# Layer 0 scatter-adds into two copies of the node sums instead of four

## The edit

The constant `ACCS` goes from 4 to 2. With it scatter `j` waits for scatter `j - 2` and not `j - 4`; the copies 2 and 3 of both layers are gone, and so are 12 of the 18 zeroing transfers in setup; node stage 1 loads two copies per step and leaves out the addition at line 525. In edge stage 0 SyncE zeroes copy 1 of layer 1 as it did, in the same places, so the other two hunks change nothing for these inputs.

```diff
-ACCS = 4
+ACCS = 2
@@ edge_phase, SyncE
-                            for copy in ((1,), () if x_window else (2, 3))[b]:
-                                zero_part(sp, k, 1, copy, part)
+                            if b == 0:
+                                zero_part(sp, k, 1, 1, part)
@@
-                    sp.wait_ge(k.zeroed[1], 16 * (ZERO_PARTS + 1 if x_window else ZEROINGS))
+                    sp.wait_ge(k.zeroed[1], 16 * ZEROINGS)
```

## The computation

```python
edge_index = jnp.stack([src, dst])
h = jnp.maximum(_layernorm(x, axis=-1), 0.0)
x = x + _L0_gnn_ref(h, edge_attr_3, edge_attr_64, ..., edge_index)
h = jnp.maximum(_layernorm(x, axis=-1), 0.0)
x = x + _L1_gnn_ref(h, node_vec1, src, dst, edge_attr_4, edge_attr_64, ...)
return x

# inside layer 0 (layer 1 has the same shape)
src, dst = (edge_index[0], edge_index[1])
xs, xv = s[dst], v[dst]                          # gather by node
...                                              # tp: message of each edge
agg = jax.ops.segment_sum(tp, src, num_segments=N) / DENOM
out_s = agg[:, :96] @ W_out_s + skip_s
out_v = jnp.einsum('nmi,mk->nki', agg[:, 96:].reshape(N, 128, 3), W_out_v) + skip_v
fs, gate = silu(out_s[:, :64]), sigmoid(out_s[:, 64:96])
```

## Baseline

| what | value |
|---|---|
| median of 3 runs | 6120.44 us (6119.97 to 6121.27) |
| the profiled execution's own time | 6126.05 us |
| its span in the trace | 6124.2 us |
| busy share of the span | PE 84%, VectorE 70%, GpSimd 70%, ScalarE 48% |
| first and last scatter of edge stage 0 begin at | 347.9 us and 3573.0 us |
| TensorE busy in 500 to 3500 us, granted clock | 2933.8 us of 3000, 1.00 |
| first load of node stage 1 into `acc` tiles | 3582.1 us |
| VectorE, ScalarE, TensorE busy in 3580 to 3860 us | 101.7, 69.5, 95.2 us of 280 |
| zeroing of layer 0's copies on GpSimd's queue | 18 transfers of 812.5 KB |

### One profiled run, no edit

How to read it: one execution, slowest core, us unless ns; L and a number is a source line. 1 busy time by engine, 2 the same in 40 slices (tenths; PEclk the granted TensorE clock), 3 DMA queues, 4 the chain that set the end, 5 groups by cost and what they waited for, 6 DMA issues and landing times. The chain is left out here.

```text
span 6124.2 us, 167124 instructions
## 1 busy us (share of the span) xinstructions
PE 5123.3 (84%) x54616; PEld 4229.5 (69%) x54616; DVE 4266.9 (70%) x10027; ACT 2935.4 (48%) x8897; POOL 4280.5 (70%) x3229
## 2 busy tenths in 40 slices
PE   2799999999999999999999923588888888888870
PEld 1488888888888888888888812366666666666660
DVE  5277878787877777787878723476676666666662
ACT  0277777777777777777777612222222222222220
POOL 0068888888888888888888820377777777777760
PEclk9999999999999999999999955699999999999995
DMA  4267667676766677677767633344444444444432
GB/s 172 73 130 126 122 115 122 115 121 116 121 116 120 117 118 119 118 119 117 120 116 121 109 96 119 87 101 100 101 101 101 101 101 101 100 101 101 101 94 116
DMA packets 666101, 683.23 MB, mean 112 GB/s; under 512 B 213072, under 2 KB 596600, under 8 KB 666048
## 3 DMA queue, kind: packets, MB, share of 16 engines
q0 software_dynamic: 309856, 303.73, 33.3%
q1 hardware_dynamic: 328392, 353.31, 20.0%
q10 hardware_dynamic: 27800, 25.60, 1.3%
HBM read 457.00 MB, written 225.31 MB: 111 GB/s over the span
## 5 line engine op out<-in xcount | busy, mean ns | idle before, releaser
L990 POOL DMA_INDIRECT acc<-e_outs,e_slot x1600 | 2737.3, 1711 | 810.8 <-issue 612.7
L1025 POOL DMA_INDIRECT e_xg<-table,e_idx x1600 | 1531.9, 957 | 854.1 <-issue 513.3
L1047 PE MATMUL psum<-fc,e_hid 64*125 64x224 f32 x3200 | 821.1, 377 | 75.2 <-ACT e_hid L1272 68.5
L1122 PE MATMUL psum<-e_mapped,e_same 125*125 125x194 f32 x3200 | 739.0, 352 | 12.7 <-DVE e_mapped L1476 5.8
L1312 ACT ACTIVATE e_mapped<-psum 125x448 f32<-125x448 f32 x800 | 435.5, 544 | 545.6 <-PE psum L1110 545.6
L1047 PEld LDWEIGHTS psum<-fc,e_hid 64*125 64x125 f32 x3200 | 530.1, 184 | 224.0 <-issue 217.2
L1122 PEld LDWEIGHTS psum<-e_mapped,e_same 125*125 125x125 f32 x3200 | 498.7, 186 | 242.4 <-issue 193.3
L1388 ACT ACTIVATE e_agg_sb<-psum 128x480 f32<-128x480 f32 x200 | 114.2, 571 | 1133.6 <-PE psum L1213 1089.5
L1568 DVE TENSOR_TENSOR e_msg<-e_xg,psum 125x1024 f32<-125x1024 f32 x200 | 244.2, 1221 | 589.4 <-DMA e_xg<-table,e_idx 304.5
L1053 PE MATMUL psum<-e_xw,e_hot 64*125 64x160 f32 x3200 | 649.9, 323 | 0.0
L1096 PE MATMUL psum<-ident,e_msg 125*128 125x125 f32 (+1 forms) x4800 | 646.7, 270 | 0.0
(11 more groups left out here) (166 smaller groups left out, 10393.9 us busy)
## 6 DMA issues: line engine op xcount, KB each, us to landing
e_ef<-in_ef SPq DMA_DIRECT2D x400, 250.0 KB
e_keyrow<-in_src_row SPq DMA_DIRECT2D x200, 500.0 KB
e_row_of<-in_dst_row SPq DMA_DIRECT2D x400, 125.0 KB
nodes_acc<-acc SPq DMA_DIRECT2D x60, 468.8 KB
acc<-e_outs,e_slot POOLq DMA_INDIRECT x1600, 3.7
e_xg<-table,e_idx POOLq DMA_INDIRECT x1600
acc<-e_win_outs SPq DMA_DIRECT2D x200, 96.0 KB
e_xw<-table SPq DMA_DIRECT2D x400, 40.0 KB
```

The lines of the kernel that those rows point to most:

```text
L990: pool.indirect_dma_start(k.acc[layer][j % ACCS], bass.IndirectOffsetOnAxis(ap=slot[b][:, j:j + 1], axis=0), outs[b][:, j, :], None, compu ...
L1025: pool.indirect_dma_start(xg[b][:, j, :], None, k.table[layer], bass.IndirectOffsetOnAxis(ap=idx_in[b][:, j:j + 1], axis=0)).then_inc(gath ...
L1047: return nc.tensor.matmul(w_ps[q % 2][0:P, j * WCOLS:(j + 1) * WCOLS], hid[b][half:half + 64, cols:cols + P], fc2[half:half + 64, 0:WCOLS] ...
L1122: ins = nc.tensor.matmul(sums_ps[0:P, j * SUMS:(j + 1) * SUMS], same[b][:, 2 * q + j, :], row, start=True, stop=True)
```

## Expected

GpSimd's 1600 scatters were taken to pace edge stage 0. From 6120 us, 95 us for late landings were added, 85 for node stage 1 and 5 for zeroing subtracted, giving 6125 us; range 6035 to 6270.

## Timing with the edit

Run time went up by 10.8%.

The kernel takes 6781.44 us (median of 4 runs, 6771.75 to 6787.63) against 6120.85 us before, a ratio of 1.1077 (95% interval 1.1057 to 1.1096). The forecast was 6125 us, with a range up to 6270.

What follows compares the result with a forecast made beforehand.

Steps and rivals of the forecast that it cites:

- GpSimd sets the pace of edge stage 0, and what a scatter waits longer is lost for good: Edge stage 0: GpSimd's 1600 scatters start every 2.016 us with steady 0.30 us idle, so any longer wait adds time.
- The landing counts from the start of the instruction: Edge stage 0: the 3.7 us median landing runs from scatter start, read from the first scatter, 347.89 to 351.72 us.
- From landing to next start it is 0.2 us: Edge stage 0: estimated time from landing to next start, letting the median scatter just make the 4.03 us.
- 649 of 1600 land just in the idle time before the scatter that would wait for them, and perhaps one in ten later still: Edge stage 0: the upper part of the landings misses the 4.03 us, costing 0.06 us a scatter on average.
- The sum of the loss, 95 us: Edge stage 0: 0.06 us a scatter on average from landings that come too late, 95 us in all.
- The savings, 90 us: Node stage 1 saves 85 us by the dropped addition and fewer loads; less zeroing in setup saves perhaps 5.
- The 72.4 us that the addition of the four copies waited for loads: Node stage 1: time waited on loads, which should shrink by some 55 us with two of five loads per step gone.
- The strongest other way, 0.15 us for each scatter, 6270 us: Edge stage 0: landings vary more under load or are seen later, 240 us less 90; chance of slower 0.43.
- The lower end of the range, 6035 us: Edge stage 0: nearly all scatters land in time and 6035 us remain; chance of faster 0.42.
- the 5 us for the zeroing: Setup: less zeroing gives perhaps 5 us, since no scatter was seen waiting for it.

## Review

### Why the prediction was wrong

The main cause of the measured outcome is the wait for the scatter two places before. A scatter-add into a copy may start only when the last one into it has landed, which takes 3.4 us or more, and 0.79 us more pass from the landing to that start. That is 4.2 us at the least. Two scatters took 4.03 us, so GpSimd, which paces edge stage 0, now waits at four scatters in five (1247 of 1599 idle times are over 0.35 us). With four copies kept and only this wait moved from four places to two, the kernel took 6872 us, 751 us more than before; the scatters took 3972 us in place of 3225.

Point by point:

- *GpSimd sets the pace of edge stage 0, and what a scatter waits longer is lost for good.* Right in the main. The span grew by 661.6 us = 749.0 us in the scatters, less 88.5 us of savings, plus 1.1. But GpSimd's idle times grew by some 854 us, and 105 us of that came back, as the scatter instructions themselves got shorter.
- *The landing counts from the start of the instruction.* Right: a scatter at 2027.83 us that lands after 5.9 us lets the second one after it start at 2034.47 us. The row from which it was read shows less than that: the idle time of 0.30 us before the third scatter is put down to the first one's landing, but with four copies the third scatter waits for none.
- *From landing to next start it is 0.2 us, estimated from the idle 0.30 us between two scatters.* This is the step that failed first. The 0.30 us is the gap of a wait that was already met. After a wait that is not met yet the scatter starts 0.79 us after the landing (in 665 of the 692 scatters that had to wait and whose landing is on record). With it the median scatter has no room: 3.6 + 0.79 = 4.39 us, 0.36 us more than the 4.03 that two scatters took. The trace also shows why four copies hid this. GpSimd's own wait instructions stand in it (line 989; each also counts up a semaphore). With four copies such a wait was done 3.7 us before its scatter started, by the median, while scatters ahead of it were still running; after the change the scatter starts 0.75 us after its wait is done (1277 of 1600 within 0.74 to 0.77). So the restart ran beside other scatters before, and only 0.30 us showed as idle time.
- *649 of 1600 land just in the idle time before the scatter that would wait for them, and perhaps one in ten later still.* This failed too. The median of 3.7 us and the maximum of 6.3 were taken for the whole, but the profile's row on the scatters had a landing for 1000 of the 1600 only. Of the five that start between 2014.5 and 2022.4 us in the trace before it has two, 3.5 and 4.0 us. By the DMA packets' own records (the last of the 16 four-byte packets that end a scatter, plus the 0.34 us after which the recorded landings come) two of the other three took 5.4 and 5.1 us. Of all 1600, 545 landed later than 4.03 us and 304 later than 5: a third, not a tenth, came too late. The holes are whole places in the order of the scatters: two groups have 16 scatters, each with a semaphore of its own, and six of these 16 have no landing in the row. In these six fall 296 of the 304 landings over 5 us.
- *The sum of the loss, 95 us.* Both terms were too small. A replay of the trace before on paper shows how much each was worth: every scatter starts after the one before it with its own duration and 0.30 us, and after the landing two places back plus the restart. With the restart at 0.2 us but the real landings the loss comes to 373 us; with 0.79 us as well, to 765 us; measured were 749. So the landings were worth some 280 us of the miss, and the restart some 390. These are calculations from the trace, and no exact ones: for waits three places back the same replay gives 53 us, where 157 were measured, as landings change when the scatters move.
- *The savings, 90 us.* Right in size: 88.5 us between the traces, and 90.8 us between the changed kernel and one with four copies that waits two places back as well. Not right in its terms: 77.8 us came where 85 were forecast, in node stage 1, and 10.7 before the first scatter, where 5 were. The 72.4 us that the addition of the four copies waited for loads were read as waits within the stage; 53.8 of them lie ahead of its first step, where VectorE has nothing to do before the scatters end and the first loads arrive (52.7 us after the change). What was saved in node stage 1 fits a stage whose data moves at one rate. Before, 3582 to 3860 us:

```profile
DMA packets 16491, 32.97 MB, mean 119 GB/s; under 512 B 365, under 2 KB 9115, under 8 KB 16490
```

 After, 4320 to 4520 us:

```profile
DMA packets 13889, 23.37 MB, mean 117 GB/s; under 512 B 264, under 2 KB 9014, under 8 KB 13888
```

 9.6 MB less at 119 GB/s are 81 us; 77.8 were measured from the last scatter to the first products of edge stage 1. That this rate sets the stage is argued from it, as no run tried it. The wait for loads gave some 12 us of it (18.6 to 6.5 after the first step), the addition 21.5, and ScalarE's waits for its stores of the skip terms fell from 57.5 to 23.2 us.
- *The strongest other way, 0.15 us for each scatter, 6270 us.* The right mechanism, landings that are late or seen late, and three times too small: 0.47 us a scatter. The lower end of the range, 6035 us, left out the 5 us for the zeroing; with them it would be 6030, which changes nothing here.

What the loads do was shown by leaving them out. With the keys of the first two groups used in all groups, which alone changes nothing (6784.9 us), a key broadcast cut from 500 KB to one row gives 6593.8 us, and feature and row-index loads cut as well 6452.7 us. With features and row indices cut alone the kernel takes 6728.7 us. So the three loads, by the late landings beside them, are worth 332 us, and the keys are the larger part of it, with about as many bytes as the others. The parts don't add up, since the loads stand side by side; cutting features and row indices is worth 53 us beside the keys and 141 us without them. It had been expected that cutting features and row indices would take most of the stalls away, and that was wrong. The key rows are read in pieces of 4 KB and the others of 2 KB, and they are issued first; which of the two makes them worse was not tried. With all three cut, the scatters still take 401 us more than before: this is the floor of landing and restart, but for 73 us of idle times above 1 us.

The Trainium skill, page "DMA: Bandwidth & Descriptors", section "Anatomy of one DMA — SWDGE (gpsimd) path", puts a fixed cost of about 2 us on a DMA that GpSimd issues. It says that most of this is the wait until the write is confirmed. The traces agree with the size if it is counted from the end of the instruction: a scatter of 1.54 us lands 3.5 us after its start, 1.96 us after its instruction ends. They do not show the confirmation as most of it: the last scatter after the change ends its instruction at 4312.79 us, its 128 row packets run from 4313.36 to 4314.45 us, and it has landed at 4314.80 us, 0.34 us behind them.

The Trainium skill, page "DMA: Bandwidth & Descriptors", section "Queues, rings and completion order", says that a DMA engine takes turns between the queues that have work for it. A landing of 5.9 us beside SyncE's loads, and 35 instead of 287 landings over 5 us with the keys cut to one row, fit this; no run here shows the turns themselves.

### What to carry to other kernels

A chain of DMAs that wait for each other needs its whole loop priced: issue to landing, plus the time from the landing to the next start, and that last part is not the gap between two issues whose wait was long met (0.30 us here, against 0.79). Price it at late landings, not at the median, and look whether the row of landings covers all of them; here it had 1000 of 1600, and nearly all late ones were among the rest. Spare buffers that seem idle by the median may hold the slack for bursts of other loads: waiting for the scatter three places before cost 157 us and two places before 749, where with four places nearly every idle time was the usual 0.30 us.

### What the runs showed of the hardware

- From a landing to the start of an indirect DMA on GpSimd that waits for it: 0.79 us, where the same instruction follows its predecessor after 0.30 us if the wait is long met.
- Adding into two DRAM copies or into four, and into many rows or into those of two groups, takes the same time: 3972 us with four copies, 3974 with two, and 3970 with two and the rows of two groups, for 1600 scatters that wait two places back.
- Loads of about the same size delayed the scatters beside them differently: cut alone to one row of each transfer, the 500 KB broadcast of keys gave back 191 us, and the 500 KB of features and row indices 53 us. The keys are also issued first and in larger pieces; the two were not told apart.
